# Queries and keys of the attention layer kept in fp32: one product per score block in place of three on split halves

**Profile.** How to read it: one execution, slowest core, us unless ns; L and a number is a source line. 1 busy time by engine, 2 the same in 40 slices (tenths; PEclk the granted TensorE clock), 3 DMA queues, 4 the chain that set the end, 5 groups by cost and what they waited for, 6 DMA issues and landing times.

```text
span 496.7 us, 9068 instructions; the slowest of 8 cores (485.3 to 496.7 us)
## 1 busy us (share of the span) xinstructions
PE 392.9 (79%) x3371; PEld 299.2 (60%) x3371; DVE 395.7 (80%) x912; ACT 262.3 (53%) x419; POOL 233.8 (47%) x235
## 2 busy tenths in 40 slices
PE   3879989647886868878888979888898768888771
PEld 2657777536775855556656667666665546656550
DVE  3489999888889765779789887869687756599987
ACT  3424454311333234757667766757676654467672
POOL 1234665435435152626346482826526504466563
PEclk9979999986999985989899998979899998799997
DMA  7901112521112179300000000000000000000000
GB/s 204 285 40 67 43 44 86 183 113 42 54 74 80 48 204 355 122 0 1 3 2 1 1 1 2 3 1 1 1 3 1 3 1 0 1 1 0 0 3 21
DMA packets 9979, 26.05 MB, mean 52 GB/s; under 512 B 816, under 2 KB 2352, under 8 KB 9680
## 3 DMA queue, kind: packets, MB, share of 16 engines
q1 hardware_dynamic: 9936, 25.48, 15.2%
HBM read 16.82 MB, written 8.65 MB: 51 GB/s over the span
## 4 chain that ended last, share of the span: by engine, by line
DVE 39%; PE 31%; issue 16%; POOL 6%; ACT 3%; DVEq 0%; POOLq 0%
PE ps L1388 7%; PE ps L1362 6%; PE ps L1340 5%; DVE probs_first L995 4%; DVE search_halves L1168 4%; DVE probs_second L1002 3%; PE ps L1351 3%; DVE rec L852 2%; DVE xn L355 2%; DVE sa L849 2%; DVE small L1181 2%; DVE small L1184 2%; POOL rstd L344 1%; PE ps L1446 1%; PE ps L1431 1%
## 5 line engine op out<-in xcount | busy, mean ns | idle before, releaser
L555 POOL TENSOR_TENSOR dense<-rot,dense 128x512 fp32r<-128x512 f32 x48 | 61.4, 1281 | 108.6 <-ACT dense L690 108.6
L676 ACT ACTIVATE probs_first<-probs_first 128x1024 f32<-128x1024 f32 x64 | 67.7, 1058 | 44.2 <-DVE probs_first L995 43.3
L995 DVE SCALAR_TENSOR_TENSOR probs_first<-ps,cst 128x1024 f32<-128x1024 f32 x64 | 76.3, 1217 | 10.0 <-PE ps L1362 9.7
L1362 PE MATMUL ps<-dense 32*128 32x512 f32 (+1 forms) x768 | 53.2, 379 | 18.1 <-DVE probs_first L995 10.1
L1002 DVE SCALAR_TENSOR_TENSOR probs_second<-ps,cst 128x1024 f32<-128x1024 f32 x32 | 39.2, 1225 | 28.9 <-PE ps L1362 27.9
L550 POOL TENSOR_TENSOR hl<-h,hh 128x512 fp32r<-128x512 f32 x32 | 41.0, 1284 | 28.0 <-ACT hh L707 27.7
L1362 PEld LDWEIGHTS ps<-dense 32*128 32x128 f32 x768 | 32.3, 191 | 32.5 <-issue 16.5
L682 ACT ACTIVATE probs_second<-probs_second 128x1024 f32<-128x1024 f32 x32 | 33.9, 1060 | 30.7 <-DVE probs_second L1002 30.7
L344 POOL TENSOR_TENSOR rstd<-vareps,minus_half 128x4 f32<-128x4 f32 x24 | 24.4, 1019 | 52.0 <-DVE vareps L332 51.8
L1388 PE MATMUL ps<-probs_first,vx 128*32 128x256 f32 x512 | 45.6, 431 | 0.8 <-ACT ot L773 0.8
L384 PE MATMUL ps<-cst,xn 128*128 128x128 f32 x96 | 16.3, 294 | 26.8 <-DVE xn L355 18.0
(11 more groups left out here) (186 smaller groups left out, 1071.4 us busy)
## 6 DMA issues: line engine op xcount, KB each, us to landing
expert_weights_split<-halves SPq DMA_DIRECT2D x16, 512.0 KB, 2.8
raw<-w_dram SPq DMA_DIRECT2D x2, 2048.0 KB, 11.1
w1h<-expert_weights_split SPq DMA_DIRECT2D x4, 512.0 KB, 12.1
w1l<-expert_weights_split SPq DMA_DIRECT2D x4, 512.0 KB, 14.0
w2h<-expert_weights_split SPq DMA_DIRECT2D x4, 512.0 KB, 13.5
w2l<-expert_weights_split SPq DMA_DIRECT2D x4, 512.0 KB, 15.3
cst<-consts_dram SPq DMA_DIRECT2D x1, 897.5 KB, 8.6
fh<-ints_dram SPq DMA_DIRECT2D x1, 576.0 KB, 16.8
```

The lines of the kernel that those rows point to most:

```text
L555: pool.tensor_tensor(slots(r, LO), rot[:, r % 2, :], slots(r, HI).bitcast(F32), ALU.subtract).then_inc(a_lo, 1)
L676: act.activation(p, p, ACT.Exp, scale=12.0 ** -0.5).then_inc(a_p, 1)
L995: dve.scalar_tensor_tensor(probs_first[:, k % 2, 2 * pair:2 * pair + 2, :, :].rearrange("p q i t -> p (q i) t"), ps[:, 2 + 2 * pair:4 + 2 ...
L1362: mm = pe.matmul(dst(q), dense[rows, ring, kp, KEY + j, keys], dense[rows, ring, qp, at:at + 2, queries], start=(i == 0), stop=(i == 2))
```

**Timings so far.**

| | before |
|---|---|
| time, median of 3 runs (all) | 499.68 us (496.09, 499.68, 500.24) |
| span of the profiled execution, slowest core | 496.7 us |
| spans of the 8 cores | 485.3 to 496.7 us |
| TensorE matmul busy | 392.9 us (79%) |
| VectorE busy | 395.7 us (80%) |
| ScalarE busy | 262.3 us (53%) |
| GpSimd busy | 233.8 us (47%) |
| high halves on ScalarE | 48, 29.9 us, 622 ns each |
| low halves on GpSimd | 48, 61.4 us, 1281 ns each |
| rotations on VectorE | 48, 32.8 us, 683 ns each |
| score matmuls | 768, 53.2 us busy |

**Task.**

```python
Q = jnp.concatenate([Qc, rope(Qr)], axis=-1)     # 16 heads, 8 + 4 wide
K = jnp.concatenate([Kc, rope(Kr)], axis=-1)
scores = jnp.einsum('bhqd,bhkd->bhqk', Q, K)
scores = jnp.clip(scores, -80.0, 80.0)
scores = jnp.where(causal, scores, -jnp.inf)
weights = jax.nn.softmax(scores / jnp.sqrt(jnp.float32(d_qk)), axis=-1)
attn = jnp.einsum('bhqk,bhkd->bhqd', weights, V)
```

**Modification.**

`dense` holds fp32 in one part where it held a high and a low part; the space that this and `rot` leave stays unused, so that later buffers lie where they were. The rotation writes its slot itself, and waits for the scores that last read the slot. The high and low halves are gone. A score block is one set of four fp32 matmuls, and first scores wait for the rotation. The projections, the values and the expert layer keep their split halves.

```diff
-        dense = cut("dense", RING * 2 * SIDES * HALVES * T, ("p (n a k t) -> p n a k t", dict(n=RING, a=2, k=SIDES * HALVES)), R32)
-        rot = cut("rot", 2 * 2 * T, ("p (a t) -> p a t", dict(a=2)))
+        dense = cut("dense", RING * SIDES * HALVES * T, ("p (n k t) -> p n k t", dict(n=RING, k=SIDES * HALVES)))
+        used[0] += RING * SIDES * HALVES * T + 2 * 2 * T
...
-        def slots(r, part):
+        def slots(r):
             n, side = r // SIDES, r % SIDES
-            return dense[:, n % RING, part, HALVES * side:HALVES * side + HALVES, :].rearrange("p k t -> p (k t)")
+            return dense[:, n % RING, HALVES * side:HALVES * side + HALVES, :]
...
-            def low_half(r):
-                pool.wait_ge(a_hi, r + 1)
-                pool.tensor_tensor(slots(r, LO), rot[:, r % 2, :], slots(r, HI).bitcast(F32), ALU.subtract).then_inc(a_lo, 1)
-
-
             def phase3(s, par):
                 for m in range(MACROS):
-                    if live(s):
-                        for p in steps_at(m):
-                            low_half(s * STEPS + p)
...
-            def high_half(r):
-                n = r // SIDES
-                act.wait_ge(a_qk, r + 1)
-                if n >= RING:
-                    act.wait_ge(a_s, 3 * HALVES * (n - RING + 1))
-                act.activation(slots(r, HI), rot[:, r % 2, :], ACT.Copy).then_inc(a_hi, 1)
...
-                    if live(s):
-                        high_half(s * STEPS + steps_at(m)[0])
                     if live(s - 1):
                         exp_second(k)
-                    if live(s) and m % 2 == 0:
-                        high_half(s * STEPS + steps_at(m)[1])
...
             def rotate(r):
                 dve.wait_ge(a_proj, r + 1)
-                if r >= 2:
-                    dve.wait_ge(a_lo, r - 1)
+                if r // SIDES >= RING:
+                    dve.wait_ge(a_s, 3 * HALVES * (r // SIDES - RING + 1))
                 at = C_TABQ if r % SIDES else C_TABK
-                dve.tensor_tensor(rot[:, r % 2, :].rearrange("p (k t) -> p k t", k=HALVES),
+                dve.tensor_tensor(slots(r),
...
             def scores(k, dst, keys, queries, signals):
                 ring, j = k // HALVES % RING, k % HALVES
-                for i, (kp, qp) in enumerate(((HI, HI), (HI, LO), (LO, HI))):
-                    for q in range(4):
-                        rows = slice(SLOT * q, SLOT * q + SLOT)
-                        at = QUERY + HALVES * j
-                        mm = pe.matmul(dst(q), dense[rows, ring, kp, KEY + j, keys], dense[rows, ring, qp, at:at + 2, queries],
-                                       start=(i == 0), stop=(i == 2))
-                        if i == 2 and q in signals:
-                            mm.then_inc(a_s, 1)
+                for q in range(4):
+                    rows = slice(SLOT * q, SLOT * q + SLOT)
+                    at = QUERY + HALVES * j
+                    mm = pe.matmul(dst(q), dense[rows, ring, KEY + j, keys], dense[rows, ring, at:at + 2, queries],
+                                   start=True, stop=True)
+                    if q in signals:
+                        mm.then_inc(a_s, 1)
 
 
             def first_scores(k):
-                pe.wait_ge(a_lo, SIDES * (k // HALVES) + 2 + k % HALVES)
+                pe.wait_ge(a_qk, SIDES * (k // HALVES) + 2 + k % HALVES)
```

More of the change, by code:

```diff
@@ L83 @@
 C_LIM = C_TAB + 2 * T
-HI, LO = range(2)
 KEY, QUERY = 0, HALVES
@@ L400, in build @@
         a_s, a_cl, a_p, a_av, a_ot = sem("p3_scores_done"), sem("p3_clipped"), sem("p3_probs_ready"), sem("p3_av_done"), sem("p3_av_copied")
-        a_hi, a_lo = sem("p3_qk_hi_ready"), sem("p3_qk_lo_ready")
         a_f1, a_fd, a_ftok, a_f2, a_oT, a_wo, resid3 = (sem("p3_out_turned"), sem("p3_denominators"), sem("p3_out_normalised"),
```

**Predicted.** TensorE was taken to set the pace in steady attention, and VectorE's rotation waiting for GpSimd's low halves to bind at the stage's start. Sum: 499.7 - 5 + 2 + 1, about 497.5 us, range 489 to 505.

**Outcome.** The edit saved 1.5% of the run time.

The changed kernel took 490.52 us (488.65 to 491.11, 4 runs) against 498.02 us for the kernel before on the same chip: a ratio of 0.985, 95% interval 0.980 to 0.990. On the chip of the experiments the pair was measured once more, 492.09 against 497.54 us, 0.990 (0.984 to 0.995).

A forecast was written before the change was run, and what follows sets the result against it.

The forecast's parts named there:

- where the clock is at its lower level the added columns cost more, about 1 us in all: Score blocks run at TensorE's lower clock: the added columns of the fp32 products cost more there, about 1 us in all.
- The start of the stage: Attention's ramp: three GpSimd low halves in the chain, 3.8 us, with high halves ahead; 3 to 6 us off, 5 booked.
- Later I count nothing: Attention after its start: GpSimd works far ahead of use, so removing the halves gains nothing there.
- The products: Score blocks on TensorE: first scores 1.10 against 0.97 us, second even; 4 us lost over 32 blocks, perhaps half hidden.
- The strongest way to slower: Score blocks: fp32 row groups run one after another, adding 132 us, time near 630 us; chance 7 in 100.

**Why the prediction was right in direction and too small.**

The forecast was 497.5 us from 499.7 (its terms add up to 497.7), within 489 to 505; the time came out at 490.52 us from 498.02, a ratio of 0.985 (0.980 to 0.990). The direction and the range held, but the gain was more than three times the 2.2 us that were forecast, within 1% had been given the better chance (0.48 against 0.33 for faster by over 1%), and the main cause of the gain was missing from the sum. With the sum's own terms at their measured size and the clock left as it was, the kernel would have come out about 4 us slower (an estimate: 1.8 us gained at the start, 5.6 us lost to the longer products, both below). So the direction was luck.

**The main cause: TensorE's clock stopped falling.** In the kernel before, the granted clock fell to its lower level for a few us at a time, and 29 of 40 later tiles (third to seventh of the eight, on eight cores, each some 27 us long and cut where VectorE makes the low half of the tile's tokens) had such a fall; after the change 5 of 40 had. What it is worth is read from these five tiles. With none fallen they would take 25.44 + 26.16 + 26.70 + 26.72 + 26.69 = 131.7 us before (fastest core of each; the fourth number, for the sixth tile, from the run without halves, as the kernel before had a fall there on every core) and 26.17 + 26.35 + 3 x 27.29 = 134.4 us after. They took 139.4 and 136.0 us. So the work grew by 2.7 us, the falls shrank from 7.7 to 1.6 us, and 3.4 us were left over. The prediction's step that failed is "where the clock is at its lower level the added columns cost more, about 1 us in all": it took the time at the lower level as given, when the change itself took most of it away. The medians of the stretches give the whole account: 1.8 us less before the first scores, 0.9 us more in the second tile (31.3 to 32.1 us), 3.4 us less in the five tiles, the last two as before (48.0 and 47.9 us), 2.4 us less behind the last scores.

**It is the products that do this.** With the halves removed and three products kept (all on the rotated values, their low parts left out), 9 of 40 tiles ran at the full clock and the time was 0.998 of the kernel before (0.995 to 1.002). With fp32 products and the halves kept it was 26 of 40, and 0.996 (0.992 to 1.000). Both together: 35 and, measured again, 33 of 40, and 0.985 and 0.990. In the timed runs the mean granted clock of the median core tells the same: 0.928 before, 0.929 without halves, 0.943 with the products alone, 0.949 with both. By time alone it is not settled whether the two parts add or help each other: their product, 0.998 x 0.996 = 0.994, lies within the second interval of the whole change (0.984 to 0.995) and outside the first (0.980 to 0.990).

**How the products do it is settled in part.** Issuing one of the three fp32r products twice, so that four times the score columns pass as they seem to in fp32, also held the clock: 31 of 40 tiles with the halves, 19 of 20 on four cores without. So a fourth product held the clock in these tiles in fp32r too, and the format is not needed for it. Whether the fuller blocks do it or the shorter waits that come with them stays open: the wait at the head of the sixth tile was 1.60 us with three fp32r products, 1.43 us with one fp32 product and 1.37 us with four fp32r products, each with the halves and without, and no run changes the one without the other. But those kernels took 1.008 and 1.000 of the time before. Their tile at the full clock is 27.42 us, 0.1 us over fp32; their last two tiles took 49.2 to 52.0 us against 47.9 to 49.6 in the changed kernel, and the stretch after the last scores 94.5 us with the halves and 92.4 without, against 91.8 and 90.2 in two profiles of the changed kernel (medians of the cores). Why fp32 fares better there stays open.

**After the last scores**, where no instruction was changed, the median core went from 94.2 to 91.8 us. In every kernel of this study this stretch came as one of a few lengths that go with the clock: in the changed kernel 90.2 us at 0.93 on core 0 and 95.4 us at 0.87 on core 2. From the profile of the changed kernel, the stretch from about the last scores to the end, core 0:

```profile
398.10:488.30 90.20, 64.33 (x341) 47.74 (x333) 71.18 (x254) 53.99 (x89) 47.75 (x42) 0.93 0.01 4
```

and core 2:

```profile
391.80:487.20 95.40, 68.72 (x341) 51.05 (x333) 72.31 (x254) 54.00 (x89) 47.79 (x42) 0.87 0.01 4
```

Before, 2 of 8 cores had the short length (under 91 us); of 16 cores in two profiles of the changed kernel 11 had. The medians go with the format: 91.8, 91.8 and 90.2 us in the three profiles with fp32 products, one of them with the halves, and 94.2, 93.8, 94.5 and 92.4 us in the four with fp32r. That this gain follows from the change is argued from these counts, not shown by a run made for it.

**The start of the stage: right in kind, too large.** The prediction took 5 us off the start of the stage, from three low halves in the chain and the high halves ahead of them. From first rotation to first scores it was 1.8 us (17.4 to 15.6 us, and 15.6 us with the halves alone removed, 17.5 us with them kept). Two of the three low halves stood in the chain within the second tile (some 31 us, from 5 us before the first scores on), and there nothing was gained: at a mean clock of 0.84 that tile took 30.1 us with the halves and 30.1 to 30.2 us without them beside three products, and 31.6 us with and without them beside fp32. A subtraction that stands in the chain is worth its length only if nothing else would have ended the wait as late.

**"Later I count nothing" for the halves: right at the full clock.** A tile took 26.73 us with and 26.72 us without them, though ScalarE and GpSimd lost 3.1 and 8.4 us of work in it; the fourth tile alone gained 0.35 us. Through the clock they count a little: with fp32 products 26 later tiles ran at the full clock with them, 35 and 33 without.

**The products: right mechanism, sized too small.** An fp32 product is recorded as two instructions, as forecast. First scores were put at 1.10 us and measured 1.14; second scores were called even with 0.63 us and measured 0.71. That is 0.25 us a block on TensorE, 1.0 us a tile, of which 0.6 us shows in the tile's length (27.31 against 26.73 us). Over the stage, each part compared at the same clock, it was 5.6 us where 3 us were booked (2, and 1 for the lower level): 1.5 us in the second tile at 0.84, 2.7 us in the five tiles, 1.4 us in the last two at 1.00 (46.5 us with three products and no halves, 47.9 us after). The size of the term for the lower level was near where the clock stays low: the second tile, which is the one that stays there longest in every kernel, lost 0.9 us more than a tile at the full clock. What the sum lacked is that the falls in the later tiles would go away. The Trainium skill, "FP8 and Floating Point Precision", section "TensorE Precision Notes", says that true fp32 takes four passes through the array. The trace of the changed kernel agrees: in the weighing, four fp32 products of 256 columns side by side, eight instructions, start at 287.15 us and the next group at 287.60, 0.45 us later, and four times 256 columns at 2.4 GHz are by estimate 0.43 us.

**The strongest way to slower did not come.** Row groups running fp32 one after another would have cost 132 us; eight instructions in 1.14 us are four products side by side.

**What to carry to other kernels.**

Read the granted clock by stretch before booking a change of TensorE's work: here each fall cost a tile of 27 us 1.6 to 3 us, more than the 0.6 us by which the longer products lengthened it. Compare stretches at the same clock to price the work, and count the stretches that fell to price the clock; a sum at one clock misses the larger term. Work taken from engines that wait anyway (61 us of GpSimd and 30 us of ScalarE here) pays only where no other work would have ended the wait as late, which here was 1.8 us at the start of the stage, and whatever it does to the clock.

**What the runs showed that was not expected.**

More work on TensorE made its stretch shorter: with four fp32r products in place of three the five later tiles took 137.0 us against 139.4 us. The same wait of TensorE at the head of a tile (1.47 us, in the kernel before) was followed by a fall of the clock once and not the next time. In a fall a matmul of 256 columns starts 0.21 us after the one before it (in the kernel before, those at 298.79 and 299.00 us) and at the full clock 0.12 us (in the changed kernel, those at 294.53 and 294.65 us), a ratio of 1.75 where the two levels, 1.2 and 2.4 GHz, have 2. And cores that run the same instructions fell into a few patterns of falls: two cores of the changed kernel took 90.2 and 95.4 us for the same 341 matmul instructions after the last scores.
